# Splitting the weight blocks of the late attentions in four parts, spread over the tiles

### Which function is being tuned?

```python
def _cross_attention(q_in, kv_in, wq, bq, wk, bk, wv, bv, wo, bo, bias_k, bias_v):
    qh = (q_in @ wq + bq).reshape(b, q_len, H, K)          # H = 16 heads, K = 128
    kh = (kv_in @ wk + bk).reshape(b, t, H, K)
    vh = (kv_in @ wv + bv).reshape(b, t, H, K)
    kh = jnp.concatenate([kh, jnp.broadcast_to(bias_k, (b, 1, H, K))], axis=1)
    vh = jnp.concatenate([vh, jnp.broadcast_to(bias_v, (b, 1, H, K))], axis=1)
    logits = jnp.einsum('bqhk,bthk->bhqt', qh, kh) / scale
    weights = jax.nn.softmax(logits, axis=-1)
    return jnp.einsum('bhqt,bthk->bqhk', weights, vh).reshape(b, q_len, H * K) @ wo + bo

h = _layer_norm(x, ln1_scale, ln1_offset);    x = x + _cross_attention(h, xf_1, ...)
h = _layer_norm(x, ln2_scale, ln2_offset);    x = x + _cross_attention(h, xf_2, ...)
h = _layer_norm(x, ln_mlp_scale, ln_mlp_offset)
return x + jax.nn.gelu(h @ w_fc1 + b_fc1, approximate=False) @ w_fc2 + b_fc2
```

### What was edited?

The split of a block is put in the plan as four parts of 512 columns. `fetch` no longer puts it there at once but in a list, `parts`. Two parts are taken from the list at the start of each item of the plan, and after each column block (`co`) of a linear product; what is left of a block is put ahead of its first use. In the attentions all four low parts are GpSimd's; in the MLP two are GpSimd's and two VectorE's, as the halves were. The next block is loaded to `raw` after the last part.

```diff
+PARTS = 4
     def fetch(upto=len(ORDER)):
...
             busy[place(n)] = True
-            do("weights" if n >= PLAIN else "plain_weights", n)
+            if n >= PLAIN:
+                parts.extend(("weights_part", n, k) for k in range(PARTS))
+            else:
+                do("plain_weights", n)
+
+    def split_some(count=2):
+
+        for part in parts[:count]:
+            do(*part)
+        del parts[:count]
 
     def use(tag):
         fetch(BLOCK[tag] + 1)
         assert BLOCK[tag] < fetched[0]
+        split_some(sum(part[1] <= BLOCK[tag] for part in parts))
...
         for co in range(CT):
             do("linear", tag, co)
+            split_some()
         done(tag)
...
     def next_item(*piece):
 
+        split_some()
         if piece:
             do(*piece[:4])
...
     def mlp_block(hf, g, name, beside=()):
...
         for co in range(CT):
             do("linear", tag, co)
+            split_some()
             if beside:
                 do(*beside.pop(0))
...
-        def cuts(n):
-
-            if unit_x(0, "q", 0) <= ORDER[n][0] < unit_m(0, 0):
-                return [(0, UNIT)]
-            return [(0, UNIT // 2), (UNIT // 2, UNIT)]
+        def part_of(tile, k):
+
+            return flat(tile)[:, k * UNIT // PARTS:(k + 1) * UNIT // PARTS]
+
+        def low_parts(n, of):
+
+            alone = unit_x(0, "q", 0) <= ORDER[n][0] < unit_m(0, 0)
+            first = PARTS if alone else PARTS // 2
+            return range(first) if of == "gpsimd" else range(first, PARTS)
...
         def scalar(e):
-            def weights(n):
+            def weights_part(n, k):
                 s = ORDER[n][1]
...
                 q.wait_ge(*RAW.at(n))
-                for c0, c1 in cuts(n):
-                    e.activation(flat(w_hi[s][:, :, :])[:, c0:c1], raw[:, c0:c1], ACT.Copy).then_inc(*W_HI.mark(n, c0))
+                e.activation(part_of(w_hi[s][:, :, :], k), raw[:, k * UNIT // PARTS:(k + 1) * UNIT // PARTS], ACT.Copy).then_inc(*W_HI.mark(n, k))
...
         def gpsimd(e):
+            def weights_part(n, k):
+                if k in low_parts(n, "gpsimd"):
+                    s = ORDER[n][1]
+                    q.wait_ge(*W_HI.at(n, k))
+                    minus(e, part_of(w_lo[s][:, :, :], k), raw[:, k * UNIT // PARTS:(k + 1) * UNIT // PARTS],
+                          part_of(w_hi[s][:, :, :], k)).then_inc(*W_LO_P.mark(n, k))
...
         def sync(e):
+            def weights_part(n, k):
+                if k == PARTS - 1:
+                    weights(n)
```

More of the change, by code:

```diff
@@ L454, in make_plan @@
     plan = []
-    fetched, busy = [0], {}
+    fetched, busy, parts = [0], {}, []
     def do(*piece):
@@ L968, in weights_ready @@
             def weights_ready(n):
-                q.wait_ge(*W_LO_P.at(n))
-                if len(cuts(n)) > 1:
-                    q.wait_ge(*W_LO_D.at(n))
+                q.wait_ge(*W_LO_P.at(n, low_parts(n, "gpsimd")[-1]))
+                if low_parts(n, "vector"):
+                    q.wait_ge(*W_LO_D.at(n, PARTS - 1))
             def input_ready(tag, ct):
@@ L1342, in weights @@
                 q.wait_ge(*RAW.at(n))
-                for c0, c1 in cuts(n):
-                    e.activation(flat(w_hi[s][:, :, :])[:, c0:c1], raw[:, c0:c1], ACT.Copy).then_inc(*W_HI.mark(n, c0))
+                e.activation(part_of(w_hi[s][:, :, :], k), raw[:, k * UNIT // PARTS:(k + 1) * UNIT // PARTS], ACT.Copy).then_inc(*W_HI.mark(n, k))
+            def weights(n):
+                for k in range(PARTS):
+                    weights_part(n, k)
             def taken(tag, co):
@@ L1648, in weigh @@
                     e.activation(q_pair[0][:, :, bb * L:(bb + 1) * L], o_raw, ACT.Copy).then_inc(*HI.mark("o", group, bb))
-            does = {f.__name__: f for f in (weights, linear, linear_by_input, score0, turn0, norm_a, norm_m, norm_b, norm_c, split_rows, barrier, r_sq, r_std,
+            does = {f.__name__: f for f in (weights_part, linear, linear_by_input, score0, turn0, norm_a, norm_m, norm_b, norm_c, split_rows, barrier, r_sq, r_std,
                                             r_state, r_aff, r_hi, r_take, r_bonus, r_tanh, r_tanh2, r_decay, r_start, r_centred, r_stdy, r_gn,
@@ L1664, in vector @@
             q = Waits(e)
-            def weights(n):
[L1667 to L1671, removed]
+            def weights_part(n, k):
+                if k in low_parts(n, "vector"):
+                    s = ORDER[n][1]
+                    q.wait_ge(*W_HI.at(n, k))
+                    minus(e, part_of(w_lo[s][:, :, :], k), raw[:, k * UNIT // PARTS:(k + 1) * UNIT // PARTS],
+                          part_of(w_hi[s][:, :, :], k)).then_inc(*W_LO_D.mark(n, k))
+            def weights(n):
+                for k in range(PARTS):
+                    weights_part(n, k)
             def taken(tag, co):
@@ L1934, in weigh @@
                     minus(e, q_pair[1][:, :, bb * L:(bb + 1) * L], o_raw, q_pair[0][:, :, bb * L:(bb + 1) * L]).then_inc(*LO.mark("o", group, bb))
-            does = {f.__name__: f for f in (weights, linear, linear_by_input, score0, weigh0, norm_a, norm_b, norm_c, split_rows, barrier, r_cen, r_inv, r_normed,
+            does = {f.__name__: f for f in (weights_part, linear, linear_by_input, score0, weigh0, norm_a, norm_b, norm_c, split_rows, barrier, r_cen, r_inv, r_normed,
                                             r_lo, r_xxx, r_mixed, r_vlo, r_own_v, r_kv, r_scan, r_y, r_invy, r_gated, r_add,
@@ L1947, in gpsimd @@
             q = Waits(e)
+            def weights_part(n, k):
+                if k in low_parts(n, "gpsimd"):
+                    s = ORDER[n][1]
+                    q.wait_ge(*W_HI.at(n, k))
+                    minus(e, part_of(w_lo[s][:, :, :], k), raw[:, k * UNIT // PARTS:(k + 1) * UNIT // PARTS],
+                          part_of(w_hi[s][:, :, :], k)).then_inc(*W_LO_P.mark(n, k))
             def weights(n):
-                s, (c0, c1) = ORDER[n][1], cuts(n)[0]
-                q.wait_ge(*W_HI.at(n, c0))
-                minus(e, flat(w_lo[s][:, :, :])[:, c0:c1], raw[:, c0:c1], flat(w_hi[s][:, :, :])[:, c0:c1]).then_inc(*W_LO_P.mark(n))
+                for k in range(PARTS):
+                    weights_part(n, k)
             def r_mixx(layer, hf, name, ct):
@@ L1995, in barrier @@
                 barrier_waits(q, place)
-            does = {f.__name__: f for f in (weights, r_mixx, r_shift, r_own_value, r_fv_add, r_recv, r_gate, barrier)}
+            does = {f.__name__: f for f in (weights_part, r_mixx, r_shift, r_own_value, r_fv_add, r_recv, r_gate, barrier)}
             q.wait_ge(*FIRST.at("ones"))
@@ L2026, in weights, with weights_part @@
                 if n + 1 < len(ORDER):
[L2027 to L2031, removed]
+                    q.wait_ge(*W_HI.at(n, PARTS - 1))
+                    q.wait_ge(*W_LO_P.at(n, low_parts(n, "gpsimd")[-1]))
+                    if low_parts(n, "vector"):
+                        q.wait_ge(*W_LO_D.at(n, PARTS - 1))
                     load_raw(n + 1)
+            def weights_part(n, k):
+                if k == PARTS - 1:
+                    weights(n)
             def ctx0_load(hf, bb):
@@ L2112, in linear @@
                     e.dma_start(out[:, co, tag[1], :], x[:, co, tag[1], :]).then_inc(*STORED.mark(tag[1], co))
-            does = {f.__name__: f for f in (plain_weights, weights, ctx0_load, second_half, early_load, small_load, ctx_stage, barrier, load_rows, move_row,
+            does = {f.__name__: f for f in (plain_weights, weights_part, ctx0_load, second_half, early_load, small_load, ctx_stage, barrier, load_rows, move_row,
                                             ctx_next, linear)}
```

### What does the profiler show before the change?

One profiled execution on the slowest core, in us unless ns is written; L12 is line 12 of the kernel. 1 busy time (PEld: TensorE's weight loads), 2 busy tenths in 40 slices (PEclk: granted clock), 3 DMA queues, 4 the chain that ended last, 5 costly groups with the idle time before them and its releaser, 6 DMA issues.

```text
span 3131.2 us, 37100 instructions
## 1 busy us (share of the span) xinstructions
PE 2914.7 (93%) x14360; PEld 2231.4 (71%) x14360; DVE 1751.2 (56%) x3448; ACT 1209.0 (39%) x2736; POOL 752.4 (24%) x364
## 2 busy tenths in 40 slices
PE   8988998998997899999999999999999899999899
PEld 4533444443443698888888888888888788888788
DVE  1138868488894355455565465565465565464442
ACT  1122323222233244445444344444454354353432
POOL 0026646365553111211211111211111111111010
PEclk9988899998998899999999999999999999999999
DMA  4311011020112000101110111110111110110110
GB/s 191 153 53 41 27 52 41 27 73 8 41 54 107 14 28 28 54 28 50 58 41 28 41 41 48 60 41 28 41 41 47 61 41 28 41 41 28 41 43 35
DMA packets 33086, 152.41 MB, mean 49 GB/s; under 512 B 5696, under 2 KB 14912, under 8 KB 18448
## 3 DMA queue, kind: packets, MB, share of 16 engines
q1 hardware_dynamic: 32912, 150.04, 13.8%
HBM read 148.06 MB, written 1.84 MB: 48 GB/s over the span
## 4 chain that ended last, share of the span: by engine, by line
PE 75%; DVE 14%; ACT 7%; issue 3%; DMA 1%; POOL 1%; SPq 0%; ACTq 0%; DVEq 0%; POOLq 0%
PE ps L1040 18%; PE ps L1134 13%; PE ps L1247 5%; PE ps L1249 5%; PE ps L1248 5%; PE ps L1267 3%; PE ps L1265 3%; PE ps L1266 3%; PE ps L1302 3%; DVE scratch L1918 3%; ACT w_hi L1344 2%; PE ps L1174 2%; PE ps L1289 2%; PE ps L1214 2%; DVE pt L951 2%
## 5 line engine op out<-in xcount | busy, mean ns | idle before, releaser
L951 POOL TENSOR_TENSOR w_lo<-raw,w_hi 128x2048 fp32r<-128x2048 f32 (+1 forms) x72 | 313.4, 4352 | 1744.5 <-ACT w_hi L1344 1744.5
L1265 PE MATMUL ps<-ctx_hi,w_hi 128*128 128x376 f32 x1024 | 348.9, 341 | 3.2 <-DVE q_lo L1685 3.2
L1266 PE MATMUL ps<-ctx_lo,w_hi 128*128 128x376 f32 x1024 | 344.2, 336 | 0.0
L1267 PE MATMUL ps<-ctx_hi,w_lo 128*128 128x376 f32 x1024 | 343.6, 336 | 0.0
L1247 PE MATMUL ps<-w_hi,ctx_hi 128*128 128x512 f32 (+1 forms) x768 | 308.0, 401 | 9.1 <-DVE ctx_lo L951 5.5
L1985 POOL TENSOR_TENSOR buf<-buf,r 128x896 f32<-128x896 f32 x128 | 270.3, 2113 | 179.8 <-DVE buf L1833 152.6
L1625 ACT ACTIVATE scratch<-ps,soft 112x376 f32<-112x376 f32 x256 | 147.0, 574 | 407.1 <-DVE soft L1914 406.6
L1248 PE MATMUL ps<-w_lo,ctx_hi 128*128 128x512 f32 (+1 forms) x768 | 304.0, 396 | 0.0
L1249 PE MATMUL ps<-w_hi,ctx_lo 128*128 128x512 f32 (+1 forms) x768 | 303.3, 395 | 0.0
L1833 DVE TENSOR_TENSOR_SCAN buf<-w,ps 128x448 f32<-128x448 f32 x256 | 269.0, 1073 | 9.3 <-PE ps L1214 4.0
L1302 PE MATMUL ps<-pt,v_hi 128*128 128x224 f32 (+1 forms) x768 | 219.0, 320 | 58.7 <-DVE pt L951 58.7
(11 more groups left out here) (277 smaller groups left out, 6132.2 us busy)
## 6 DMA issues: line engine op xcount, KB each, us to landing
raw<-weights SPq DMA_DIRECT2D x72, 1024.0 KB, 4.8
plain<-weights SPq DMA_DIRECT2D x40, 1024.0 KB, 4.8
ctx_raw<-ctxT SPq DMA_DIRECT2D x48, 188.0 KB, 2.4
r<-ctxT SPq DMA_DIRECT2D x3, 752.0 KB, 7.0
k<-ctxT SPq DMA_DIRECT2D x3, 752.0 KB, 9.8
w<-ctxT SPq DMA_DIRECT2D x3, 752.0 KB, 12.5
v<-ctxT SPq DMA_DIRECT2D x3, 752.0 KB, 15.2
x<-xT SPq DMA_DIRECT2D x2, 896.0 KB, 13.8
```

The costliest lines, as they stand in the source:

```text
L951: return e.tensor_tensor(dst, src, hi.bitcast(F32), ALU.subtract)
L1265: e.matmul(ps[:, bank, 0:SP], hi, ctx_pair[0][:, bb, ct, :], start=ct == 0, stop=False)
L1266: e.matmul(ps[:, bank, 0:SP], hi, ctx_pair[1][:, bb, ct, :], start=False, stop=False)
L1267: m = e.matmul(ps[:, bank, 0:SP], lo, ctx_pair[0][:, bb, ct, :], start=False, stop=ct == CT - 1)
```

### How fast was the old version?

| | before |
|---|---|
| time, median of 3 runs | 3129.46 us (3123.86 to 3132.12) |
| profiled execution, own time | 3133.02 us |
| its span | 3131.2 us |
| PE busy | 2914.7 us, 93% |
| PE weight loads busy | 2231.4 us, 71% |
| DVE busy | 1751.2 us, 56% |
| ACT busy | 1209.0 us, 39% |
| POOL busy | 752.4 us, 24% |
| chain that ended last | PE 75%, DVE 14%, ACT 7%, issue 3% |

### Did it help?

| | before | after |
|---|---|---|
| time, median | 3126.66 us (4 runs, 3123.66 to 3132.12) | 3052.55 us (4 runs, 3048.97 to 3058.48) |
| span of the profiled execution | 3131.2 us | 3050.7 us |
| PE idle in it (span less busy) | 216.5 us | 153.0 us |
| DVE busy | 1751.2 us | 1664.7 us |
| ACT busy | 1209.0 us | 1228.3 us |

A forecast was written before the change was run, and what follows sets the result against it. TensorE bounds the attentions, waiting longest for pt; stops taken as 73 us, two thirds going, nothing for late multiplies: 3129.5 - 49 = 3080.5 us, predicted 3081 us, between 3060 and 3112 us.

The forecast's parts named there:

- late multiplies: In the attentions, VectorE multiplies lasting 2.33 us instead of 0.42 us under GpSimd's w_lo; taken as mostly hidden, nothing counted.
- the wait of the weigh product for pt: TensorE's longest attention wait: 58.7 us in 67 stops on matmuls, 87.8 us on weight loads; ScalarE's w_hi copy delays pt.
- all of its 49 us: The whole forecast gain: two thirds of 73 us of attention stops for pt should go.
- The reasoning on the new place itself: Two ScalarE parts, about 1.1 us, stand before the next tile's eviction, behind o and pt evictions, where ScalarE idles (2.31 us).
- The share of two thirds: The part of the attention stops for pt, taken as 73 us, that should go: 49 us.
- the mean with the matmuls' 58.7 us: The attention stops' cost, between 58.7 us on matmuls and 87.8 us on weight loads, taken as 73 us.
- The fixed costs: Three added a block on ScalarE and GpSimd, off the path; copies about 0.5 us, GpSimd pieces about 1.15 us.
- The expected end of slower: If ScalarE lacked 1.1 us slack: 128 attention stops of about 0.6 us, 77 against 73 us, about 3145 us; chance 0.04.
- A low part one item later: Each block's w_lo is ready one item, about 4 us, later; listed as an added cost.
- less room than was thought: The room claimed for the later w_lo: three items or more between a place's release and its next use.

### Why was the prediction wrong?

The forecast was 3081 us, between 3060 and 3112 us; measured were 3052.6 us. The direction was right, and the gain was 74 us where 49 us was forecast.

**The main cause, which the prediction set aside.** Most of the gain came because GpSimd's long weight subtraction no longer held up VectorE. The prediction saw that a VectorE multiply under GpSimd's 4.6 us weight subtraction lasted 2.33 us instead of 0.42 us, and then held that these late multiplies were mostly hidden already and took nothing for them. That step failed. With GpSimd's subtraction cut to a quarter of its columns, and ScalarE's copies left whole and in their old place, the kernel before fell from 3129.3 to 3079.55 us: 49.8 us, two thirds of the whole gain, from GpSimd alone. With that subtraction put back whole in the changed kernel the time rose from 3052.6 to 3105.0 us, part of it (18.6 us on the weight loads) being waits for the low half itself. In the kernel before, 256 multiplies were busy for 165.6 us and 64 q_lo subtractions for 51.4 us; after, 106.6 and 40.0 us, with no multiply over 0.42 us. Those 70 us lay largely on TensorE's path, as VectorE makes pt right behind them: taking them away, and 10 us of stretched ctx_lo subtractions with them, brought those 49.8 us.

By the Trainium skill, SBUF — State Buffer, section "Who interferes with whom", VectorE and GpSimd have one shared pair of SBUF ports, an exclusive lock that the first to issue keeps for its whole instruction; a tensor_scalar can be in a mode that needs it, and a tensor_tensor with both inputs in SBUF needs its read side. The trace agrees: the 31 multiplies (SBUF to SBUF) and 12 q_lo (two SBUF inputs) that began under a GpSimd subtraction were stretched to as much as 2.67 and 1.58 us and ended 0.21 and 0.48 us behind it. Where VectorE began first, as at 43 multiplies of the changed kernel, it took 0.42 us as always. The v_lo subtraction of 512 columns, one of whose inputs is in PSUM, takes at most 0.694 us in either kernel, 22 times under a GpSimd subtraction before the change.

**One name of a wait, two causes.** The prediction read the wait of the weigh product for pt (87.8 us on the weight loads) as ScalarE's copy standing ahead of the pt eviction. The wait is indeed what went, down to 18.9 us. But the row of such a wait names only the last releaser, and pt comes late if ScalarE is late or if VectorE is. The wait fell to 42.6 us with ScalarE's copies as they were and GpSimd's work cut to a quarter, so about half of it (45 us) went with GpSimd's hold on VectorE alone. It fell to 59.5 us, by 28 us, when only the whole copies were moved behind the evictions. The two can't be added up to shares: the copy and the stretched multiply stand one behind the other in the same stops, and what one takes depends on the other.

**ScalarE's share.** Moving its whole copies behind the evictions, with nothing split, brought 15.7 us, while the time that the multiplies and q_lo took beyond their usual length (the stretching) rose by 15 us. The change took 3052.6 us and the kernel with GpSimd's work cut to a quarter 3079.6 us; of these 27 us some 3 us are GpSimd's at the start of the layer (below), and 24 us are left for ScalarE's side. The prediction gave this side all of its 49 us. The reasoning on the new place itself fits the runs: with all four parts, 2.48 us, at the start of one item the kernel took 3070.6 us, 18 us more than the change, with 15.0 us more stretching. But for parts the place was not needed to shorten the wait: with two parts an item in the old place, ahead of the evictions, the wait for pt was 23.0 us against 18.9 us.

**The size of the sum.** The share of two thirds was too small: of the pt waits on the weight loads 68.9 of 87.8 us went, that is 78%, and they were the better base than the mean with the matmuls' 58.7 us, since the spans fell by 80.5 us. Another 3.4 us came from a place that the prediction didn't look at. The first copy for the last layer began 2.0 us earlier, which nothing of the change explains, and the first value matmul 5.4 us (1041.1 to 1035.7 us). With the four parts together in the old place the copy began at 962.0 us and the matmul at 1037.1 us, the same 3.4 us. It is GpSimd's hold once more: ahead of that matmul TensorE waits for four VectorE instructions that make k from two SBUF inputs. The last of them took 4.91 us under the whole subtraction and 1.68 us with the pieces, and TensorE's wait for k fell from 11.5 to 8.3 us; with the subtraction whole again in the changed kernel it was 11.5 us.

**What held.** The MLP gained nothing: its first and last products of `ctx_lo` stand 80.5 and 80.6 us earlier, so all was won before it. The fixed costs are real and off the path: a part takes ScalarE 0.62 us, not 0.5 us, and four 2.48 us instead of 1.91 us; GpSimd's piece is 1.30 us, not 1.15 us. The expected end of slower, two new stops a block, did not come. A low part one item later did no harm in the change, but there was less room than was thought: with the parts a little later, or the subtraction whole, TensorE's weight loads waited 17.5 and 18.6 us for it. By the Trainium skill, VectorE: DVE Perf Modes, section "The TRN2 errata — SBUF-src ops pay a fixed extra latency per instruction", a ScalarE instruction from SBUF costs 224 cycles and one a column at 1.2 GHz. An estimate from that page is 0.613 us for 512 columns and 1.893 us for 2048; the trace has 0.621 and 1.909 us.

**What stays open.** The 24 us of ScalarE's side are only worked out by subtraction, and how they divide between shorter pieces and the later place is open. No run had ScalarE's whole copies in the new place with GpSimd's hold away.

### What carries over to other kernels?

Before a wait is priced, every engine on the way to the tile it names has to be followed; when an instruction's longest time is several times its median, look at what GpSimd does under it, and compare that group's busy time with its count times the median. A long GpSimd instruction off the critical path can be the costliest thing in a stage if VectorE works from SBUF to SBUF beside it: cut it to pieces and place them so that none is under way when such an instruction of VectorE comes due. Then look where the pieces fall, because moving the work without cutting it only traded one collision for another here, and four pieces in one row still stretched 30 multiplies.

### What was not expected of the hardware?

GpSimd's hold on VectorE is by the instruction and not by the bandwidth, and it goes both ways. At the start of the last layer, with the pieces, the two engines took turns: GpSimd's four pieces took 6.45 us instead of 4.95 us, the last k 1.68 us instead of 1.35 us, and the first three of the four r that follow 1.68 us each instead of 0.67 us. So VectorE gets in between two pieces, and one collision costs it no more than about one piece. In all, k and r took as long as before (10.97 against 11.17 us), but k, for which TensorE waits, was done 3.2 us sooner. TensorE also gave 17.0 us of busy time back, though its 14360 matmuls were the same: the mean of the weigh products that follow the stops fell from 320 to 312 ns, 6 us of it. Where the other 11 us lie was not looked into.
